# Wide products of zeros on TensorE, and another order of setup work, in the node stages of a two-layer graph network

## What was changed

TensorE multiplies zeros (a cleared buffer, p1) in products of 512 columns: four ahead of the first node product, three ahead of the transposes of the last group between the layers and one behind them. Their results are never read. The write of the layer 0 table moves from SyncE's queue to ScalarE's, and the load of XY and of the other tables behind the first loads of the edge loop. VectorE makes the window tables behind the table's groups rather than ahead of them; the broadcast of the window starts comes after the fourth group of self rows rather than after the last. The scalings of the later weights are placed behind the first rows of layer 0's loop. The two clears of the accumulator (POOL and ACT) start later.

```diff
...
 ORDER = (NG - 1, *range(NG - 1))
 LAST = N - (NT - 1) * NP
 
+BASE_AT = 3
+
 
 def tiles_of(g):
     return range(GT * g, min(GT * g + GT, NT))
...
         s_acc0 = sem("s_acc0")
         s_xa = [sem(f"s_xa{g}") for g in range(NG)]
         s_xb = sem("s_xb")
+        s_junk = sem("s_junk")
         s_f0 = sem("s_f0")
         s_f0a = sem("s_f0a")
         s_f0v = sem("s_f0v")
...
             sp.dma_start(rows_i[:, :, :], dst_rows).then_inc(s_rows, 16)
             for g in range(3, NG):
                 load_x_cols(g)
-            sp.dma_start(XY[:, :, :], x_v).then_inc(s_xld, 16)
             sp.dma_start(wts[0][:, C_HEAD:C_END], wts0[:, C_HEAD:C_END]).then_inc(s_wts[0], 16)
-            sp.dma_start(dst_i[:, :], dst_t).then_inc(s_dst, 16)
-            sp.dma_start(wts[1][:, :], wts1).then_inc(s_wts[1], 16)
-
-            sp.wait_ge(s_lohi, 1)
-            sp.dma_start(base_i[0:1, :], more[:, 0, :]).then_inc(s_tab, 16)
-            sp.dma_start(more_i[0:1, :], more[:, 1, :]).then_inc(s_tab, 16)
 
             def load_half(l, b, half, first):
                 B = NB * l + b
...
                 sp.dma_start(ftab_v[:, t[0]:t[-1] + 1, :], FT[:, t[0]:t[-1] + 1, :]).then_inc(s_ftab, 16)
 
             first_loads(0)
-            for g in range(NG):
-                sp.wait_ge(s_f0a, g + 1)
-                sp.wait_ge(s_f0v, odd_groups(g + 1))
-                table_out(g)
+            sp.dma_start(XY[:, :, :], x_v).then_inc(s_xld, 16)
+            sp.dma_start(dst_i[:, :], dst_t).then_inc(s_dst, 16)
+            sp.dma_start(wts[1][:, :], wts1).then_inc(s_wts[1], 16)
+            sp.wait_ge(s_lohi, 1)
+            sp.dma_start(base_i[0:1, :], more[:, 0, :]).then_inc(s_tab, 16)
+            sp.dma_start(more_i[0:1, :], more[:, 1, :]).then_inc(s_tab, 16)
             layer_loads(0)
             for j, g in enumerate(ORDER):
                 sp.wait_ge(s_fev, j + 1)
...
             pool.wait_ge(s_const, 5)
             pool.affine_select(out=ident[:, :], in_=ident[:, :], compare_op=ALU.not_equal, fill=1.0,
                                base=0, pattern=[[-1, P]], channel_multiplier=1).then_inc(s_const, 1)
+            pool.wait_ge(s_wready, 2)
             pool.memset(acc[:, 0:2, :], 0.0).then_inc(s_acc0, 1)
 
             def gather_body(l, b, first):
...
 
             act.dma_start(x_b[:, :, :, :].rearrange("p g c n -> p (g c n)"), x_tb).then_inc(s_xb, 16)
             act.dma_start(a_sb[:, :], attr).then_inc(s_attr, 16)
-            act.wait_ge(s_const, 5)
-            act.activation(acc[:, 2:4, :].rearrange("q c n -> q (c n)"), zero_col[:, 0:1].broadcast_to([CH, 2 * NPAD]),
-                           ACT.Copy).then_inc(s_acc0, 1)
             act.wait_ge(s_attr, 16)
             for g in range(NG):
                 act.wait_ge(s_f0, g + 1)
                 for k, i in list(enumerate(tiles_of(g)))[0::2]:
                     ins = moved(FT, g % 3, k, i)
                 ins.then_inc(s_f0a, 1)
+                act.wait_ge(s_f0a, g + 1)
+                act.wait_ge(s_f0v, odd_groups(g + 1))
+                t = tiles_of(g)
+                act.dma_start(ftab_v[:, t[0]:t[-1] + 1, :], FT[:, t[0]:t[-1] + 1, :]).then_inc(s_ftab, 16)
+            act.wait_ge(s_const, 5)
+            act.activation(acc[:, 2:4, :].rearrange("q c n -> q (c n)"), zero_col[:, 0:1].broadcast_to([CH, 2 * NPAD]),
+                           ACT.Copy).then_inc(s_acc0, 1)
             for l in range(2):
                 gate(l, NS * l, 0)
                 edge_body(l, 0, False)
...
             def scale_sums(l):
                 scaled(l, slice(S0, VF), C_S, C_S + 128, 1.0 / math.sqrt(3)).then_inc(s_wready, 1)
 
+            vec.memset(p1[:, :, :, :], 0.0).then_inc(s_junk, 1)
             vec.wait_ge(s_whead, 16)
             scale_products(0)
-            vec.wait_ge(s_rows, 16)
-            vec.tensor_reduce(more[:, 0, :], rows_i[:, :, :], AX.X, ALU.min)
-            then(vec.tensor_reduce(lo_hi[:, 1, :], rows_i[:, :, :], AX.X, ALU.max))
-            then(vec.tensor_tensor(lo_hi[:, 0, :], lo_hi[:, 1, :], more[:, 0, :], ALU.subtract))
-
-            then(vec.tensor_scalar(lo_hi[:, 1, :], lo_hi[:, 0, :], WX - WIN, 0, ALU.add, ALU.max))
-            vec.tensor_scalar(more[:, 1, :], lo_hi[:, 1, :], WX_SHIFT, None, ALU.arith_shift_right).then_inc(s_lohi, 1)
             vec.wait_ge(s_attr, 16)
             for g in range(NG):
                 if len(tiles_of(g)) > 1:
...
                     for k, i in list(enumerate(tiles_of(g)))[1::2]:
                         ins = vec.tensor_scalar(FT[:, i, :], product_ps(g % 3, k), a_sb[:, i:i + 1], None, ALU.mult)
                     ins.then_inc(s_f0v, 1)
+            vec.wait_ge(s_rows, 16)
+            vec.tensor_reduce(more[:, 0, :], rows_i[:, :, :], AX.X, ALU.min)
+            then(vec.tensor_reduce(lo_hi[:, 1, :], rows_i[:, :, :], AX.X, ALU.max))
+            then(vec.tensor_tensor(lo_hi[:, 0, :], lo_hi[:, 1, :], more[:, 0, :], ALU.subtract))
+
+            then(vec.tensor_scalar(lo_hi[:, 1, :], lo_hi[:, 0, :], WX - WIN, 0, ALU.add, ALU.max))
+            vec.tensor_scalar(more[:, 1, :], lo_hi[:, 1, :], WX_SHIFT, None, ALU.arith_shift_right).then_inc(s_lohi, 1)
             vec.tensor_scalar(a_ang[:, :], a_sb[:, :], 0.1 / math.sqrt(960), None, ALU.mult)
             vec.tensor_scalar(a_conv[:, :], a_sb[:, :], 1.0 / math.sqrt(960), None, ALU.mult)
             then(vec.tensor_tensor(a2[:, :], a_sb[:, :], a_sb[:, :], ALU.mult))
...
                     ins = vec.scalar_tensor_tensor(out=XY[:, i, :], in0=product_ps((NG + g) % 3, k), scalar=a_sb[:, i:i + 1],
                                                    in1=XY[:, i, :], op0=ALU.mult, op1=ALU.add)
                 ins.then_inc(s_xy0, 1)
-            vec.wait_ge(s_bb, 1)
-            vec.wait_ge(s_dst, 16)
-            for l in range(2):
-                ins = vec.tensor_tensor(rel[:, l, :].rearrange("p (s u) -> p s u", u=U),
-                                        dst_i[:, :].rearrange("p (s u) -> p s u", u=U),
-                                        PS[:, 7, 0:NS].unsqueeze(2).broadcast_to([P, NS, U]), ALU.subtract)
-            then(ins)
-            vec.wait_ge(s_xtab, 2)
-            vec.wait_ge(s_wts[0], 16)
-            scale_sums(0)
-            vec.wait_ge(s_wts[1], 16)
-            scale_products(1)
-            scale_sums(1)
+                if g == BASE_AT:
+                    vec.wait_ge(s_bb, 1)
+                    vec.wait_ge(s_dst, 16)
+                    for l in range(2):
+                        ins = vec.tensor_tensor(rel[:, l, :].rearrange("p (s u) -> p s u", u=U),
+                                                dst_i[:, :].rearrange("p (s u) -> p s u", u=U),
+                                                PS[:, 7, 0:NS].unsqueeze(2).broadcast_to([P, NS, U]), ALU.subtract)
+                    then(ins)
+                    vec.wait_ge(s_xtab, 2)
 
             def add_window(k, at, width):
                 part = acc[:, :, ds(at, width)]
...
                 vec.wait_ge(s_iota, l + 1)
                 vector_rows(T, 0, NB * l)
                 rows_summed(l, 0, T, 0)
+                if l == 0:
+                    vec.wait_ge(s_wts[0], 16)
+                    scale_sums(0)
+                    vec.wait_ge(s_wts[1], 16)
+                    scale_products(1)
+                    scale_sums(1)
                 edge_body(l, 0, True, False)
                 with vec.Fori(1, NB - 1) as b:
                     edge_body(l, b, False, False)
...
                                 pe.wait_ge(s_xhot[l], v + 1)
                                 sums(k, hot_x[:, :, :], WX).then_inc(s_xscat[l], 1)
 
-            def products(l, g, pair, ca, cb):
+            def junk_products(n, bank):
+
+                flat = p1[:, :, :, :].rearrange("p k u c -> p (k u c)")
+                for _ in range(n):
+                    pe.matmul(PS[:, bank, :], flat[:, 0:P], flat[:, :], start=True, stop=True)
+
+            def products(l, g, pair, ca, cb, first=False):
                 for k, i in enumerate(tiles_of(g)):
                     pe.matmul(product_ps(pair, k)[:, 0:P], x_a[:, NP * i:NP * i + NP], wts[l][:, ca:ca + P],
                               start=True, stop=True)
+                if first:
+                    pe.wait_ge(s_xb, 16)
                 for k, i in enumerate(tiles_of(g)):
                     r = slice(V1 * (k % 2), V1 * (k % 2) + V1)
                     ins = pe.matmul(product_ps(pair, k)[:, P:D], x_b[r, g, k // 2, :], wts[l][r, cb:cb + 32],
...
                 for j in range(NG):
                     if j + 1 < NG:
                         conv_products(0, j + 1)
+                    if j == NG - 1:
+
+                        pe.wait_ge(s_v, NG - 1)
+                        junk_products(3, 3)
                     transposes(j)
+                    if j == NG - 1:
+                        junk_products(1, 3)
                     pe.wait_ge(s_xT, j + 1)
                     if j > 0:
                         pe.wait_ge(s_fev, j)
```

(13 more changed lines are left out.)

## What the kernel has to compute

```python
f0 = x0 @ Wl1_0 * a * inv8                      # node products: the table
f1 = einsum('num,uv->nvm', x1, Wl1_1) * a * inv32
sc = self products of the same x                # x0 @ Wsc0, x1 . Wsc1
h = silu(edge_scalars @ Wfc1);  w = h @ Wfc2    # 192 weights per edge
e0, e1 = f0[edge_src], f1[edge_src]             # gather of table rows
mid = [w0*e0*sh0, w3*(e1.sh1)/sqrt(3), w1*e0*sh1, w2*e1*sh0]
n = segment_sum(mid, edge_dst)                  # scatter to nodes
x = layernorm(x + sc + alpha(n) * (n @ Wl2))    # layer 0; a mean of messages
# layer 1: the same with other weights, and cos(angle)*sc + sin(angle)*conv
```

## The kernel as it stood

| | |
|---|---|
| median of 3 runs | 2154.05 us (2151.8 to 2154.65) |
| profiled execution | 2153.41 us, span 2151.6 us |
| busy share PE, DVE, ACT, POOL | 89%, 78%, 69%, 70% |
| node products ahead of layer 0 on PE | from 7.69 to 46.34 us |
| first message of layer 0 complete (L699) | 57.0 us |
| last gather of layer 0 to first gather of layer 1 on POOL | 1023.1 to 1097.59 us |
| node products for self rows of layer 1 on PE | 1092.2 to 1111.6 us |
| first edge product of layer 1 (L850) | 1112.04 us |

### One profiled run, no edit

One profiled execution on the slowest core, in us unless ns is written; L12 is line 12 of the kernel. 1 busy time (PEld: TensorE's weight loads), 2 busy tenths in 40 slices (PEclk: granted clock), 3 DMA queues, 4 the chain that ended last, 5 costly groups with the idle time before them and its releaser, 6 DMA issues.

```text
span 2151.6 us, 56976 instructions
## 1 busy us (share of the span) xinstructions
PE 1915.4 (89%) x17391; PEld 1624.6 (76%) x17392; DVE 1677.2 (78%) x4501; ACT 1488.4 (69%) x5259; POOL 1510.8 (70%) x1593
## 2 busy tenths in 40 slices
PE   8998998998898988988888988988989889899886
PEld 6787777777777777777767877777777777777776
DVE  4788888888888888887637888888888888888875
ACT  2687777777777777776446877777777777777764
POOL 4677777777777777777146777777777777777761
PEclk9999999999999999999959999999999999999999
DMA  6233333333333333333122333333333333333321
GB/s 176 63 75 75 74 75 74 74 75 74 74 75 74 75 74 74 75 74 73 24 56 66 75 75 74 74 75 74 74 75 74 75 74 74 75 74 75 74 66 38
DMA packets 162663, 158.02 MB, mean 73 GB/s; under 512 B 85603, under 2 KB 136216, under 8 KB 162618
## 3 DMA queue, kind: packets, MB, share of 16 engines
q0 software_dynamic: 75264, 128.55, 24.9%
q1 hardware_dynamic: 87130, 28.40, 5.6%
q10 hardware_dynamic: 224, 0.47, 0.1%
HBM read 151.19 MB, written 6.10 MB: 73 GB/s over the span
## 4 chain that ended last, share of the span: by engine, by line
issue 21%; DVE 20%; POOL 20%; PE 18%; DMA 15%; ACT 3%; DVEq 2%; POOLq 1%; ACTq 0%; SPq 0%
POOL e_src L360 20%; DMA e_src<-ftab,idx 14%; PE PS L867 9%; DVE msg L692 3%; PE PS L859 3%; DVE hot L594 3%; DVE t L665 3%; PE PS L910 2%; PE PS L850 2%; DVE p L689 2%; DVE msg L699 2%; DVE hT L649 2%; DVE msg L691 1%; DVE msg L696 1%; ACT e_sh L405 1%
## 5 line engine op out<-in xcount | busy, mean ns | idle before, releaser
L360 POOL DMA_INDIRECT e_src<-ftab,idx x1568 | 1483.1, 946 | 543.0 <-issue 467.9
L867 PEld LDWEIGHTS PS<-hot,msg 128*97 128x97 f32 x12544 | 1135.0, 169 | 302.0 <-issue 168.9
L867 PE MATMUL PS<-hot,msg 128*97 128x97 f32 x12544 | 1194.8, 254 | 158.9 <-ACT msg L412 81.5
L412 ACT ACTIVATE msg<-p,sh 128x64 f32<-128x64 f32 x3136 | 790.7, 335 | 410.2 <-DVE p L689 409.8
L405 ACT ACTIVATE e_sh<-e_src,sh 128x160 f32<-128x160 f32 x1568 | 539.8, 417 | 6.2 <-DMA e_src<-ftab,idx 1.0
L657 DVE TENSOR_TENSOR em<-e_src,PS 128x384 f32<-128x384 f32 x392 | 216.8, 553 | 278.9 <-DMA e_src<-ftab,idx 278.2
L859 PE MATMUL PS<-w_sb,hT 64*128 64x192 f32 x3136 | 370.1, 352 | 35.5 <-DVE hT L649 17.2
L859 PEld LDWEIGHTS PS<-w_sb,hT 64*128 64x128 f32 x3136 | 253.4, 188 | 81.2 <-DVE hT L649 33.3
L850 PE MATMUL PS<-es,w_sb 32*128 32x256 f32 x784 | 277.0, 433 | 2.3 <-issue 1.8
L389 ACT ACTIVATE sig<-PS 128x256 f32<-128x256 f32 x392 | 145.1, 370 | 153.9 <-PE PS L850 153.9
L665 DVE TENSOR_REDUCE t<-em 128x128 f32<-128x384 f32 x392 | 229.6, 586 | 0.0
(11 more groups left out here) (104 smaller groups left out, 412.7 us busy)
## 6 DMA issues: line engine op xcount, KB each, us to landing
e_src<-ftab,idx POOLq DMA_INDIRECT x1568
es<-es_t SPq DMA_DIRECT2D x196, 64.0 KB
ftab<-FT SPq DMA_DIRECT2D x12, 320.0 KB, 3.0
idx<-src_t SPq DMA_DIRECT2D x196, 4.0 KB
sh<-sh_t SPq DMA_DIRECT2D x196, 16.0 KB
XY<-x_nodes SPq DMA_DIRECT2D x1, 2000.0 KB, 14.0
nodes_out<-XY SPq DMA_DIRECT2D x6, 320.0 KB
x_a<-x_ta SPq DMA_DIRECT2D x6, 256.0 KB, 7.2
```

The lines of the kernel that those rows point to most:

```text
L360: pool.indirect_dma_start(out=e_src[:, q, u, :], out_offset=None, in_=ftab, in_offset=bass.IndirectOffsetOnAxis(ap=idx[:, half, k:k + 1], ...
L412: ins = act.activation(msg[:, k, u, 1 + m, 0:S0], p1[:, k, u, :], ACT.Copy, scale=sh[:, half, k * U + u, 1 + m:2 + m])
L867: ins = pe.matmul(s_ps(k)[:, c, 0:width], msg[:, k, u, c, :], onehot[:, u, :], start=(u == 0), stop=(u == U - 1))
```

## Measured

Faster: a run takes 1.1% less time than it did.

The changed kernel takes 2132.32 us (median of 4 runs, 2130.12 to 2133.06), the kernel before beside it 2154.35 us: ratio 0.9891, 95% interval 0.9866 to 0.9915, 22 us less. The span of the profiled execution is 2128.3 us against 2151.6.

What follows compares the result with a forecast made beforehand. The prediction took GpSimd's gathers to bound both loops, with gains from when POOL begins and how long it then stands. It summed 11 + 6.5 + 1.5 = 19 us to forecast 2135 us, range 2126 to 2145.

Steps and rivals of the forecast that it cites:

- What bounds the loops: Both loops: GpSimd bounds them, 784 gathers of 1.25 us each, 980 us a layer, without a break except near the starts.
- The zeros ahead of the first node product raise TensorE's clock at the start: Ahead of layer 0: a group takes about 1.7 us instead of 3.0, table products end near 19 us instead of 27.
- The first gather at 25.5 us: Layer 0: table writes share the DMA engines with the XY load; first gather at 25.5 us instead of 31.09.
- The first message of layer 0 at 44 to 47 us: Layer 0: window tables made before self rows cost TensorE some idle time; first message at 44 to 47 us instead of 57.
- named this as a chance: Start: zeros don't hold the clock and late window tables push the first message to about 61 us, giving 2158 us.
- not at 46.5: Layer 0, behind 16 gathers: POOL resumes near 46.5 us instead of 57.83, a gain of 11 us.
- The middle products keep the clock up: Between the layers: zeros fill the idle 3.50 us after which the clock was halved; with the 4.74 us wait, 6.5 us together.
- the 2.2 us that were forecast: Between the layers: last group's transposes and table products gain 2.2 us; POOL starts at 1095.4 instead of 1097.59.
- the wait of 4.74 us at the 17th gather: Layer 1's loop: self rows end some 10 us earlier, so this wait at 1122.05 us goes.
- The other 9 us of stalls in layer 1's loop: Stalls up to 1161 us, said to follow the half clock; 1.5 us of them counted as gained.
- The 19 us: Whole kernel: total gain forecast, 11 at the start, 6.5 between the layers, 1.5 from other stalls.

## Review

### Why the prediction was right in the total and off in two of its terms

The time was forecast at 2135 us (2126 to 2145) and is 2132.32. The main cause of the gain is what the forecast named, TensorE's clock. The largest part comes from four products of 512 columns between the layers, whose results nobody reads: alone in the kernel before they took it from 2152.68 to 2138.77 us, 13.9 of the 20 to 22 us. But two terms of the forecast, the start of layer 0 and the stalls in the loop of layer 1, are off in opposite ways, so that the total came this close is in part luck. A stall here is what a gather on GpSimd waited beyond the usual 0.30 us.

**What bounds the loops: right.** GpSimd sets the pace. Its 784 gathers of 1.25 us are the floor of a layer, 980 us; layer 1's loop went from 993.5 to 980.5 us with the gathers themselves unchanged at 946 ns.

**The zeros ahead of the first node product raise TensorE's clock at the start: right.** Groups of the table's products follow every 1.65 us instead of 3.0, and they end at 18.0 us (27.05 before; 19 was forecast). What this gained came through the first message, not the first gather: with the new order alone the first gather came at 29.2 us and the first message at 54.8, with the zeros at the start added at 29.2 and 49.9, and the time fell by 7.9 us.

**The first gather at 25.5 us: wrong, it came at 28.72.** The forecast let the table's writes share the DMA engines with the load of XY, but put too small a price on it: 6.5 us from the end of the table's products to the first gather, where 10.7 were measured. From 10 to 26 us the core's DMA engines had work without a pause, and a 320 KB write of the table took 9.3 us to land (3.9 before). With the load of XY held back until the table had landed, the first gather came at 24.49 us. The Trainium skill, "DMA: Bandwidth & Descriptors", Issuing engines are not separate DMA queues, says that the issuing engines share the same 16 DMA engines; the trace agrees, since the move of the writes from SyncE's to ScalarE's queue did not spare them the 2 MB.

**The first message of layer 0 at 44 to 47 us: too early, it was complete at 49.6 us (57.0 before).** The window tables, which the new order puts ahead of VectorE's work on the self rows, waited for two small DMAs that took up to 4.79 us to land in the same traffic. TensorE, its buffers not freed by VectorE, stood idle for 6.56 us, its clock fell, and four of the seven groups of self rows ran at half speed (2.04 to 2.08 us for eight products). The forecast had named this as a chance and left part of it out of the sum. GpSimd, which stands still behind its 16th gather until the first message is there, resumed at 51.36 us (57.83 before), not at 46.5: a gain of 6.5 us instead of 11.

**The middle products keep the clock up: right, and they are the main cause.** Three of the four fill most of the 3.50 us of idle ahead of the last transposes (0.74 us are left), and the clock, 0.50 behind that idle time before, stays at 1.00 up to the loop. With the four products alone the kernel before took 2138.77 us against 2152.68. In the new order they brought 11.6 us without the zeros at the start (2149.28 to 2137.68 us) and 9.0 us with them (2141.37 to 2132.32). From the start of the last transposes to the end of the table's products it took 10.91 us instead of 13.15, the 2.2 us that were forecast. The time from the last gather of layer 0 to the first of layer 1 shrank by 2.14 us, but that this agrees so well is luck: between the table's end and the first gather 1.3 us were lost, and a stretch that the products don't touch, right behind layer 0's last gather, was 1.2 us shorter. Counted from the last gather of layer 0, the self rows of layer 1 were done 76.3 us later instead of 88.4, and the wait of 4.74 us at the 17th gather went.

**The other 9 us of stalls in layer 1's loop, behind the 17th gather: mis-sized.** The forecast counted 1.5 us of them as gained; all 9.2 us went. GpSimd may be four steps, 16 gathers, ahead of the messages. Before, the first message of layer 1 came 2.8 us behind the end of those 16 gathers: no reserve. Some 30 us past the loop's first edge product TensorE is without work for 3.7 us, the granted clock is 0.53 and 0.50 in the two 5 us windows behind that, and GpSimd, its buffers full, waited 5.1 us. The timeline of the kernel before shows both:

```profile
1145.98 1.66 PE L859 MATMUL PS<-w_sb,hT 64*128 64x192 f32 x8 [3.70 <-issue]
...
1154.37 0.94 POOL L360 DMA_INDIRECT e_src<-ftab,idx  x1 [5.14 <-DVE msg L699]
```

The changed kernel's TensorE has nearly the same pause, 3.28 us, and its clock falls as well (0.75 and 0.57), but its first message lies 7.9 us ahead of the end of the 16th gather, and GpSimd never waits more than the usual 0.30 us, as its timeline shows:

```profile
1122.61 1.66 PE L865 MATMUL PS<-w_sb,hT 64*128 64x192 f32 x8 [3.28 <-issue]
...
1128.77 0.94 POOL L359 DMA_INDIRECT e_src<-ftab,idx  x1 [0.30 <-DVE msg L699]
```

Nor does the half clock alone stall GpSimd: the changed kernel, without a stall, also runs at 0.51 and 0.50 from 1095 to 1105 us, in the first steps of that loop. With twelve more useless products behind the self rows of the changed kernel, the clock was full up to the loop, but the first message came 9.2 us later after the first gather. Then 8.1 us of stalls came back and the kernel took 2139.18 us. So the head start of the messages is what the loop draws on, and the clock's gain comes mostly through it. The other 3 to 5.5 us (11.2 to 13.6 us of stalls where the middle products were missing) go with a longer half clock in the loop's first steps or with a first message that is another 1.5 to 1.7 us late; the runs don't part the two.

**The new order.** It had no term of its own in the forecast. Without any of the useless products it gave 2149.28 us against 2152.68, a ratio of 0.9984.

**The sum.** The 19 us came near the 23.3 us between the two profiled spans because 3 us too much at the start (11 forecast, 8.0 measured up to the last gather of layer 0) stood against 7 us too little between the layers and in layer 1 (8 forecast, 15.2 measured).

**Left open.** What makes TensorE pause near the sixth step of a loop wasn't tried, nor the start zeros in the old order.

### What to carry to other kernels

When one engine sets the pace and others only have to keep up, look at how far the first result lies ahead of the point where that engine runs out of buffers: this reserve decides whether a later pause costs anything. Idle time of TensorE ahead of a stretch that runs just once can cost more than itself, and useless wide products in it are a cheap remedy. A table that is computed earlier can bring little while a larger load fills the DMA engines beside it (9 us earlier here, and the first gather 2.4), and a load put behind it may be the next thing that is waited for.

### What the runs showed of the hardware that was not expected

- The four scalings of the first weights on VectorE took 3.46 us in all while GpSimd cleared its part of the accumulator, and 0.53 us with that clear put behind them. In the kernel before the scalings, started at 4.17 us, ended just behind the clear, at 7.63 and 7.33 us, as its timeline shows:

```profile
1.84 5.49 POOL L341 MEMSET acc<- 97x6464 f32 x1
...
4.17 3.46 DVE L516 TENSOR_SCALAR w_sb<-w_sb 128x64 f32<-128x64 f32 x4 [4.02 <-DMA w_sb<-wts]
```

  The Trainium skill, "GPSIMD Engine Reference", Key points, says that GpSimd shares its SBUF interfaces with VectorE, and that the two contend where VectorE's instruction runs in a 2-port mode or has two SBUF inputs. These rows agree that the two contend; no run here shows the mode. Since TensorE was busy with zeros up to 7.39 us, its node products began only 0.3 us earlier than before (7.69 us).
- The granted clock was printed as 1.00 from 0 to 50 us in the kernel before, while its node products ran at half speed (2.08 us for eight against 1.16). Ahead of the first change of the clock, durations are the better witness.
- In these traces the clock never rose while TensorE ran node products alone: 38.65 us of them without a pause at the start of the kernel before, and 19.4 us between its layers, at half speed throughout. Once it was high they held it: the self rows of layer 1 in the changed kernel, 11 us, ran at 1.16 us for eight throughout.
